# The last routing steps and block 1's queries, placed elsewhere in a fused two-layer kernel

## The chip, the cores and the metric

One core of a Trainium2 chip runs the whole program. Its engines work through instruction lists of their own and meet by semaphores: TensorE (PE, matmuls), VectorE (DVE), ScalarE (ACT), GpSimd (POOL), and SyncE (SP), which here only issues DMAs and waits. The metric is the time of one execution on the device in microseconds.

## The reference

Input is `x` of 2048 tokens by 256. Layer 0 is a state-space mixer whose output is gated by a quantised gated feed-forward network, with a residual. Layer 1, which the change touches, is

```
xn = layernorm(x)
q, k, v = xn Wq, xn Wk, xn Wv          # 16 query heads of 128, 4 key/value heads, rotary turn of q and k
s  = softmax(causal(q k^T / sqrt(128))) v, concatenated, times Wo
p  = softmax(xn gate^T)                # 64 experts
top 4 experts of each token, weights normalised to sum 1
moe = sum over the 4: weight * (silu(xn W1g) * (xn W1u)) W2
x  = x + s * silu(moe)
```

All is in float32. Products that need it are made of three matmuls of rounded parts: high by high, high by low, low by high.

## The kernel before, in words

**Layer 0** takes the tokens in four blocks of 512. At the end of each it makes the keys and values of layer 1, stores them, and the router's logits `lg`. The routing of a block (softmax, top 4, counts by expert) is done by VectorE during the next block; that of the last block stands alone behind layer 0, at 445 to 461 us.

**The last routing steps** follow on VectorE, from 462 us: the count of 128-row tiles by expert, one-hot arrays `oh` of the four choices of each token, and `rank`, each token's place in its expert's list. Then four products of `oh` and `rank` (`ohs`, line 1957, 128x1024 elements each), one reduction of them to `slotf` (line 1959), the cast to `slots` (line 1960), and the cast of `tile_expert`, the expert of each tile (lines 1962 and 1963). Each is a `step`, which counts the semaphore `route_dve` up to `N_ROUTE`.

**The scatter** stands on GpSimd, behind that count: 64 indirect DMAs (line 1513), each of which writes 128 rows of `xn1_rows` to the places in `scratch["slot_x"]` that one column of `slots` names. All later expert work reads `slot_x`.

**Attention** goes in 8 passes of two heads each, a pass in 16 tiles of 128 queries (`t` 0 to 15). In tile `t` TensorE turns the probabilities of tile `t` (line 992), makes the scores of tile `t+1` (line 957), multiplies probabilities by values (line 1006) and projects the output of tile `t-1` (line 1019); VectorE moves scores out of PSUM with the row's maximum (`move_scores`, line 1987), and makes the low part of the turned probabilities (`rest`, line 2042); ScalarE makes the exponential (line 1324) and the high part (line 1342). Work of a tile is issued on each engine in one order written out by hand, and an engine never passes a waiting instruction.

**Queries** are made for 512 tokens and one head at a time. TensorE multiplies (lines 917 to 919), ScalarE copies the product to `qraw` (line 1302), and one engine turns it by the rotary tables: `rotate`, six instructions (lines 509 to 521) with one buffer, so that ScalarE copies the next product only when the turn before is through (`q_ready`). Block 0 of pass 0 is turned by GpSimd ahead of the passes. In pass 0 block 1 is asked in tile 0 (head 0) and tile 1 (head 1), block 2 in tiles 5 and 6, block 3 in tiles 9 and 10. For tiles under `FEW` = 8 VectorE turns, otherwise GpSimd. The second query of block 1 (`LATE_QUERY` = 1) is the last work of tile 1 on TensorE, ScalarE and VectorE. Block 1 is first read by the scores of tile 4, made in tile 3.

**Late remainders**: `xn1l`, the low part of the normalised input, is made for blocks 2 and 3 by VectorE (line 1994) between the first two score moves and tile 0; TensorE waits for it only ahead of the queries of those blocks.

**Experts**: 96 tiles of 128 routed rows are spread over the passes by `TILE_AT`; in pass 0 tiles 0 to 8 have none, tiles 9 to 15 two each. At the end of tile 8 TensorE turns the rows of the first (`expert_turns`, line 1029), and there it waits for their load. SyncE issues the loads in order: keys, values and tables, then

```
sp.wait_ge(route_dve, N_ROUTE)
sp.sem_inc(sp_passed, 1)
load_wo(0)
sp.wait_ge(scattered, 16 * NT * TOP)
for j in range(RAW):
    load_tile(j, j)
```

so the first four tiles are loaded when all 64 scatters have landed. `load_tile` issues three DMAs: `w1T`, `w2T` and the rows `xr` (lines 612 to 614). The late columns of the rotary tables come by the same queue; ScalarE scales them (line 1298) ahead of the first exponential.

Of the kernel before, what the change touches and what calls it, by code (L numbers as in the profile page):

```python
# [13 lines left out]
U32 = mybir.dt.uint32  # L14
# [4 lines left out]
P = 128  # L19
# [72 lines left out]
def build(nc, a, scratch, out):  # L92
    ctx = ExitStack()
    with ctx:
# [46 lines left out]
        dskip = s0("dskip", [P, NH])  # L141
        normw = s0("normw", [P, NH])
        s_gu = s0("s_gu", [P, 2, MH])
        lg = s0("lg", [P, NT, E])
        idxf = s0("idxf", [P, NT, TOP])
        carry = s0("carry", [P, E])

        work = ExitStack()
        def sw(name, shape, dt=F32):
# [76 lines left out]
        route = ExitStack()  # L226
        def rt(name, shape, dt=F32):
            return sb(name, shape, dt, route)
        last_work = rt("last_work", [P, NC * D])
        oh = rt("oh", [P, NT, TOP, E])  # L230
        ohs = rt("ohs", [P, NT, TOP, E])
        rank = rt("rank", [P, NT, E])
        cnt_i = rt("cnt_i", [E, P], I32)
        tiles = rt("tiles", [E, P])
        ends = rt("ends", [E, 1])
        past = rt("past", [E, P])
        slotf = rt("slotf", [P, NT, TOP])
        rowf = rt("rowf", [1, P])
        route.close()
        l0.close()  # L240

# [290 lines left out]
        def _(sp):  # L532
# [126 lines left out]
                load_k(0, c)  # L659
                load_v(0, c)  # L660
            load_tables(slice(BLK, T))
            sp.wait_ge(route_dve, N_ROUTE)
            sp.sem_inc(sp_passed, 1)
            load_wo(0)

            sp.wait_ge(scattered, 16 * NT * TOP)
# [776 lines left out]
        def _(pool):  # L1443
# [61 lines left out]
            for i in range(HPP):  # L1505
                rotate(pool, nc.gpsimd, i, i, 0)

            pool.wait_ge(route_dve, N_ROUTE)
            pool.wait_ge(xn1_kept, 32)
            pool.wait_ge(slots_zeroed, 16 * (NSLOTS // (2 * P)))  # L1510
            for n in range(NT):
                for k in range(TOP):
                    pool.indirect_dma_start(
                        scratch["slot_x"][:, :], bass.IndirectOffsetOnAxis(slots[:, n * TOP + k:n * TOP + k + 1].bitcast(U32), 0),
                        xn1_rows[:, n, :], None).then_inc(scattered, 16)
            pool.wait_ge(tables_ready, 6)

            def attention_pass(p, kind):
                def gather(j):

                    if j == 0:
                        for x in range(2):
                            pool.wait_ge(moe_stored[x], 16 * NSLOT_TILES // 2)
                    if j >= GATHERS:
                        pool.wait_ge(mixed, j - GATHERS + 1)
                    for k in range(TOP):
                        at = MIX[j] * TOP + k
                        pool.indirect_dma_start(  # L1528
                            rows4[:, j % GATHERS, k, :], None, scratch["slot_y"][:, :],
                            bass.IndirectOffsetOnAxis(slots[:, at:at + 1].bitcast(U32), 0)).then_inc(gathered[j % GATHERS], 16)  # L1530

                def finish(n):

                    pool.wait_ge(x1_loaded, 16)
                    pool.wait_ge(gate_ready, MIX.index(n) + 1)
                    pool.wait_ge(s1_done, p * WPP + HPP * (n + 1) + AHEAD)
                    nc.gpsimd.tensor_tensor(s1[:, n, :], s1[:, n, :], mo[:, n, :], ALU.mult).then_inc(final_chain, 1)
                    pool.wait_ge(final_chain, FINISH.index(n) + 1)
                    nc.gpsimd.tensor_tensor(x1a[:, n, :], x1a[:, n, :], s1[:, n, :], ALU.add).then_inc(res_ready, 1)

                def store(n):

                    pool.wait_ge(ym_ready, n + 1)
                    pool.dma_start(scratch["slot_y"][bass.ds(n * P, P), :], ym[:, n % 2, :]).then_inc(moe_stored[n % 2], 16)  # L1544

                for t in range(NT):
                    tiles = tiles_at(p, t)
                    if kind == FIRST and t == FEW:

                        pool.wait_ge(scattered, 16 * NT * TOP)  # L1550
                    for n in tiles[:-1]:
                        store(n)
                    if kind == LAST and queries_at(kind, t):
                        asked = sum(len(GATHER_AT.get(x, ())) for x in range(t))
                        for x in range(min(asked, GATHERS)):
                            pool.wait_ge(gathered[x], 64 * ((asked - 1 - x) // GATHERS + 1))
                    for job in queries_at(kind, t) if not (kind == FIRST and t < FEW) else []:
                        rotate(pool, nc.gpsimd, query_no(p, job), job[1], job[2])
                    for n in tiles[-1:]:
                        store(n)  # L1560
                    for j in GATHER_AT.get(t, ()) if kind == LAST else ():
                        gather(j)
                    for n in FINISH_AT.get(t, ()) if kind == LAST else ():
                        finish(n)
# [9 lines left out]
        def _(dve):  # L1574
# [357 lines left out]
            def one_hot(ks):  # L1932

                for k in ks:
                    ins = V.tensor_tensor(oh[:, :, k, :], iota_e.unsqueeze(1).to_broadcast([P, NT, E]),
                                          idxf[:, :, k:k + 1].to_broadcast([P, NT, E]), ALU.is_equal)
                step(ins)

# [14 lines left out]
            V.scalar_tensor_tensor(rank[:, 0:old, :], ps[7][:, 0:E].unsqueeze(1).to_broadcast([P, old, E]), float(P), lg[:, 0:old, :], ALU.mult, ALU.add)  # L1953
            step(V.tensor_copy(rank[:, old:, :], ps[2][:, 0:NC * E].rearrange("p (n e) -> p n e", e=E)))
            step(V.scalar_tensor_tensor(rank[:, old:, :], ps[7][:, 0:E].unsqueeze(1).to_broadcast([P, NC, E]), float(P), rank[:, old:, :], ALU.mult, ALU.add))
            for k in range(TOP):
                ins = V.tensor_tensor(ohs[:, :, k, :], oh[:, :, k, :], rank[:], ALU.mult)
            step(ins)
            step(V.tensor_reduce(slotf[:], ohs[:], AX.X, ALU.add))
            step(V.tensor_copy(slots[:], slotf[:].rearrange("p n k -> p (n k)")))  # L1960
            dve.wait_ge(route_psum, ROUTE_JOBS)
            step(V.tensor_scalar(rowf[:], ps[6][0:1, P:2 * P], float(E - 1), None, ALU.min))
            step(V.tensor_copy(tile_expert[:], rowf[:]))
            assert n_route[0] == N_ROUTE, n_route[0]


            def query_weights(p):

# [17 lines left out]
                    dve.wait_ge(s_moved, p * NTURNS + n)  # L1986
                V.tensor_scalar(prob[:, w % 2, g * BLK:g * BLK + part.shape[1]], part, -1.0, m if g else None, ALU.mult, ALU.min, accum_out=m).then_inc(s_moved, 1)  # L1987

            for i in range(HPP):
                move_scores(0, i, 0)  # L1990
            for b in range(2, NPASS):
                tok = slice(b * BLK, (b + 1) * BLK)
                dve.wait_ge(xn1_hi, b + 1)
                V.tensor_tensor(xn1l[:, :, tok], xn1T[:, :, tok], xn1h[:, :, tok].bitcast(F32), ALU.subtract).then_inc(xn1_lo_late, 1)
            dve.wait_ge(tables_ready, 6)

            def diagonals(j):

# [13 lines left out]
            def attention_pass(p, kind):  # L2012
# [50 lines left out]
                for t in range(NT):  # L2063
# [28 lines left out]
                        move_scores(p, WPP, 0)  # L2092
                    if t == 1:
                        output_weights()
                    for job in queries_at(kind, t) if kind == FIRST and t < FEW and t != LATE_QUERY else []:
                        rotate(dve, V, query_no(p, job), job[1], job[2])

                    if own == 1:
# [15 lines left out]
                        move_scores(p, w1 + HPP, g)  # L2114
                    if t == NT - 1 and kind != LAST:
                        move_scores(p, WPP + 1, 0)
                    for job in queries_at(kind, t) if kind == FIRST and t == LATE_QUERY else []:
                        rotate(dve, V, query_no(p, job), job[1], job[2])
                if kind == LAST:
                    outputs_rest(NT - 1)  # L2120
                    add_heads(NT - 1)
# [15 lines left out]
R_CUM = NPASS * R_BLOCK  # L2137
R_TILES = R_CUM + 3
R_PAST = R_TILES + 3
N_ROUTE = R_PAST + 8  # L2140

INPUTS = ["L0_attn_u", "L0_attn_in_proj_w", "L0_attn_conv_w", "L0_attn_conv_b", "L0_attn_A_log", "L0_attn_dt_bias",
          "L0_attn_D_skip", "L0_attn_norm_w", "L0_attn_o_proj_w", "L0_ffn_wq_gate", "L0_ffn_s_gate", "L0_ffn_wq_up",
# [62 lines left out]
```

## Time and profile before

| | us |
|---|---|
| median of 3 runs | 2045.48 (2044.2 to 2045.96) |
| profiled execution | 2043.96 |
| its span, first to last instruction | 2041.9 |
| TensorE busy | 1902.5 |
| VectorE busy | 1389.9 |
| ScalarE busy | 1031.2 |
| GpSimd busy | 773.2 |
| mean granted TensorE clock | 0.976 of full |

Busy times overlap. The profiled execution is one more than the three runs, on the same program; the 2 us between it and its span lie ahead of the first and behind the last instruction. Layer 0 ends at about 445 us of the span, the first exponential of pass 0 starts at 486.92, pass 0's tile 9 at about 577.

### The profile page before, as it was taken

How to read it: one execution, taken by the hardware profiler on the slowest of the kernel's cores; microseconds unless marked ns; L12 is line 12 of the kernel's file. 1: busy time of each engine (PE TensorE's matmuls, PEld its weight loads, DVE VectorE, ACT ScalarE, POOL GpSimd, SP SyncE). 2: the span in 40 equal slices, each digit the busy share in tenths (PEclk: the TensorE clock that was granted, in tenths of full speed). 3: DMA queues.
4: the chain of work that ended last, by engine and by line, in shares of the span. 5: the costliest groups of instructions: out<-in, count | busy, mean ns of one | idle time of the engine just before them, and what ended most of it. 6: DMA issues, size and time to landing. Idle time of an engine off the chain costs nothing. (4 is left out here: it accounts for less than half of the span.)

```text
span 2041.9 us, 35304 instructions
## 1 busy us (share of the span) xinstructions
PE 1902.5 (93%) x12488; PEld 1678.1 (82%) x12488; DVE 1389.9 (68%) x3518; ACT 1031.2 (51%) x2094; POOL 773.2 (38%) x735
## 2 busy tenths in 40 slices
PE   6999999953899999999999999999999999999898
PEld 5778687833789889988998898889889988998797
DVE  6587777678767567666766676667666666756676
ACT  4353535342455555555555555555555555555444
POOL 2323222227742433333334323531433334236764
PEclk9999999976999999999999999999999999999999
DMA  7530403045332221251122114211211341111231
GB/s 278 194 134 1 134 1 124 1 142 180 103 107 67 70 74 45 61 154 56 45 61 81 47 56 124 80 45 56 66 56 45 87 128 53 48 45 42 62 113 44
DMA packets 126043, 168.88 MB, mean 83 GB/s; under 512 B 14880, under 2 KB 94512, under 8 KB 125616
## 3 DMA queue, kind: packets, MB, share of 16 engines
q1 hardware_dynamic: 112608, 132.92, 21.1%
q0 software_dynamic: 12448, 33.59, 4.9%
q8 instruction: 101, 1.65, 0.3%
q14 instruction: 70, 0.57, 0.1%
q10 hardware_dynamic: 816, 0.14, 0.1%
HBM read 101.58 MB, written 65.01 MB: 82 GB/s over the span
## 5 line engine op out<-in xcount | busy, mean ns | idle before, releaser
L2042 DVE TENSOR_TENSOR ptl<-score_banks,pth 128x512 fp32r<-128x512 f32 (+3 forms) x640 | 366.5, 606 | 375.7 <-ACT pth L1342 375.3
L1342 ACT ACTIVATE pth<-score_banks 128x512 fp32r<-128x512 f32 (+3 forms) x640 | 313.8, 531 | 268.9 <-PE score_banks L992 263.1
L1324 ACT ACTIVATE prob<-prob,negmax 128x128 f32<-128x128 f32 (+15 forms) x256 | 307.7, 1202 | 133.5 <-DVE prob L1987 132.8
L1006 PE MATMUL bank<-pth,vh 128*128 128x256 f32 x1088 | 313.3, 288 | 20.5 <-DVE ptl L2042 20.3
L992 PE MATMUL score_banks<-pack,prob 128*128 128x128 f32 x2176 | 305.4, 275 | 13.2 <-DVE ptl L2042 6.8
L1006 PE MATMUL bank<-pth,vl 128*128 128x256 f32 x1088 | 307.5, 283 | 0.0
L1006 PE MATMUL bank<-ptl,vh 128*128 128x256 f32 x1088 | 307.3, 282 | 0.0
L957 PE MATMUL score_banks<-kh,qh 128*128 128x512 f32 (+3 forms) x640 | 270.9, 423 | 27.3 <-DVE prob L1987 15.6
L1987 DVE TENSOR_SCALAR_CACHE_REDUCE prob<-score_banks,negmax 128x512 f32<-128x512 f32 (+3 forms) x384 | 248.8, 648 | 48.4 <-PE score_banks L959 15.1
L992 PEld LDWEIGHTS score_banks<-pack,prob 128*128 128x128 f32 x2176 | 250.1, 141 | 28.5 <-issue 7.3
L1544 POOL DMA_DIRECT2D scratch_slot_y<-ym x128 | 71.0, 555 | 511.5 <-ACT ym L1378 495.3
L957 PE MATMUL score_banks<-kl,qh 128*128 128x512 f32 (+3 forms) x640 | 235.5, 368 | 0.0
L957 PE MATMUL score_banks<-kh,ql 128*128 128x512 f32 (+3 forms) x640 | 234.8, 367 | 0.0
L1006 PEld LDWEIGHTS bank<-pth,vh 128*128 128x128 f32 x1088 | 205.4, 189 | 32.8 <-issue 22.4
L1006 PEld LDWEIGHTS bank<-ptl,vh 128*128 128x128 f32 x1088 | 206.1, 189 | 4.8
L1006 PEld LDWEIGHTS bank<-pth,vl 128*128 128x128 f32 x1088 | 206.0, 189 | 0.0
L1987 DVE TENSOR_SCALAR_CACHE_REDUCE prob<-score_banks 128x512 f32<-128x512 f32 (+3 forms) x256 | 161.9, 633 | 64.6 <-PE score_banks L959 52.4
L509 POOL TENSOR_TENSOR qswap<-qraw,rope 64x512 f32<-64x512 f32 x60 | 77.4, 1291 | 315.1 <-ACT qraw L1302 307.2
L957 PEld LDWEIGHTS score_banks<-kh,qh 128*128 128x128 f32 x640 | 121.9, 191 | 51.3 <-DVE prob L1987 23.8
L1036 PE MATMUL bank<-xT,w1T 128*96 128x128 f32 x1024 | 135.0, 275 | 8.3 <-ACT xT L1366 8.3
L957 PEld LDWEIGHTS score_banks<-kh,ql 128*128 128x128 f32 x640 | 121.4, 190 | 19.7
L957 PEld LDWEIGHTS score_banks<-kl,qh 128*128 128x128 f32 x640 | 123.0, 192 | 13.4
(400 smaller groups left out, 3797.2 us busy)
## 6 DMA issues: line engine op xcount, KB each, us to landing
w1T<-in_L_ffn_gate_up_proj SPq DMA_DIRECT2D x128, 192.0 KB, 2.5
scratch_slot_x<-zero SPq DMA_DIRECT2D x64, 256.0 KB, 2.1
xr<-scratch_slot_x SPq DMA_DIRECT2D x128, 128.0 KB, 3.0
scratch_slot_y<-ym POOLq DMA_DIRECT2D x128, 128.0 KB, 2.9
w2T<-in_L_ffn_down_proj SPq DMA_DIRECT2D x128, 96.0 KB, 2.5
scratch_khi<-khi SPq DMA_DIRECT2D x16, 256.0 KB, 2.8
scratch_klo<-klo SPq DMA_DIRECT2D x16, 256.0 KB, 2.4
scratch_vhi<-vhi SPq DMA_DIRECT2D x4, 1024.0 KB, 5.7
```

The source lines that it names most:

```text
L509: ops.tensor_tensor(qswap[0:H2, :], qraw[H2:, :], sinq[H2:, tok], ALU.mult).then_inc(q_chain, 1)
L957: last = nc.tensor.matmul(bk, part[:, i, t // 4 % 2, q], k[:, keys], start=(x == 0), stop=(g < t // 4 and x == 2), skip_group_check=True)
L992: last = nc.tensor.transpose(bk[:, x * P:(x + 1) * P], prob[:, w % 2, b * P:(b + 1) * P], ident)
L1006: last = nc.tensor.matmul(ps[OB][:, 0:HPP * P], v[:, b, :], pt[:, b].rearrange("p i q -> p (i q)"), start=(b == 0 and x == 0), stop=(b == ...
L1036: last = nc.tensor.matmul(ps[MB][0:EI, g * P:(g + 1) * P], w1T[:, n % RAW, k, g, :], xT[:, k, :], start=(k == 0), stop=(k == KD - 1))
L1324: nc.scalar.activation(row, row, ACT.Exp, bias=negmax[:, w % 2:w % 2 + 1], scale=-1.0, accum_out=rowsum[:, t % 4, i:i + 1]).then_inc(p_rea ...
L1342: nc.scalar.activation(pth[:, 4 * g:4 * g + n, i, :], turn_bank(w, g)[:, 0:n * P].rearrange("p (b q) -> p b q", q=P), ACT.Copy).then_inc(p ...
L1544: pool.dma_start(scratch["slot_y"][bass.ds(n * P, P), :], ym[:, n % 2, :]).then_inc(moe_stored[n % 2], 16)
L1987: V.tensor_scalar(prob[:, w % 2, g * BLK:g * BLK + part.shape[1]], part, -1.0, m if g else None, ALU.mult, ALU.min, accum_out=m).then_inc( ...
L2042: V.tensor_tensor(ptl[:, at, i, :], turn_bank(w, g)[:, 0:n * P].rearrange("p (b q) -> p b q", q=P), pth[:, at, i, :].bitcast(F32), ALU.sub ...
```

## The change

The last routing steps are split. `tile_expert` is made first, then the first score move. The products of one-hot and rank stay ahead of the second score move but are written in place, in two arrays `oh_a` and `oh_b` of two choices each instead of `oh` and `ohs`; the reduction becomes two of half the size (`route_sums`), one at the end of tile 0 and one at the end of tile 1 on VectorE, with the cast to `slots` behind the second. Block 1's two queries are turned by GpSimd instead of VectorE, and the scatter (now a function, `scatter_rows`) moves behind them on GpSimd, to the head of tile 2. The late remainders go from the front of tile 0 to the ends of tiles 2 and 3, VectorE's wait for the late tables to tile 5, and SyncE no longer waits for the routing before it loads the first output weights. Buffers that are shared in place with other stages are laid out anew, so that the halves still needed in tiles 0 and 1 lie clear of what those tiles write. What is computed is the same.

```diff
--- before.py
+++ after.py
@@ -141,9 +141,9 @@
         dskip = s0("dskip", [P, NH])
         normw = s0("normw", [P, NH])
         s_gu = s0("s_gu", [P, 2, MH])
-        lg = s0("lg", [P, NT, E])
         idxf = s0("idxf", [P, NT, TOP])
         carry = s0("carry", [P, E])
+        lg = s0("lg", [P, NT, E])
 
         work = ExitStack()
         def sw(name, shape, dt=F32):
@@ -226,16 +226,18 @@
         route = ExitStack()
         def rt(name, shape, dt=F32):
             return sb(name, shape, dt, route)
-        last_work = rt("last_work", [P, NC * D])
-        oh = rt("oh", [P, NT, TOP, E])
-        ohs = rt("ohs", [P, NT, TOP, E])
+        last_work = rt("last_work", [P, 704])
         rank = rt("rank", [P, NT, E])
+        rt("gap_to_s1", [P, (77920 - 71808) // 4])
+        oh_a = rt("oh_a", [P, NT, 2, E])
         cnt_i = rt("cnt_i", [E, P], I32)
         tiles = rt("tiles", [E, P])
         ends = rt("ends", [E, 1])
         past = rt("past", [E, P])
         slotf = rt("slotf", [P, NT, TOP])
         rowf = rt("rowf", [1, P])
+        rt("gap_to_pth", [P, (94304 - 88448) // 4])
+        oh_b = rt("oh_b", [P, NT, 2, E])
         route.close()
         l0.close()
 
@@ -659,8 +661,6 @@
                 load_k(0, c)
                 load_v(0, c)
             load_tables(slice(BLK, T))
-            sp.wait_ge(route_dve, N_ROUTE)
-            sp.sem_inc(sp_passed, 1)
             load_wo(0)
 
             sp.wait_ge(scattered, 16 * NT * TOP)
@@ -1505,15 +1505,18 @@
             for i in range(HPP):
                 rotate(pool, nc.gpsimd, i, i, 0)
 
-            pool.wait_ge(route_dve, N_ROUTE)
-            pool.wait_ge(xn1_kept, 32)
-            pool.wait_ge(slots_zeroed, 16 * (NSLOTS // (2 * P)))
-            for n in range(NT):
-                for k in range(TOP):
-                    pool.indirect_dma_start(
-                        scratch["slot_x"][:, :], bass.IndirectOffsetOnAxis(slots[:, n * TOP + k:n * TOP + k + 1].bitcast(U32), 0),
-                        xn1_rows[:, n, :], None).then_inc(scattered, 16)
             pool.wait_ge(tables_ready, 6)
+
+            def scatter_rows():
+
+                pool.wait_ge(route_dve, N_ROUTE)
+                pool.wait_ge(xn1_kept, 32)
+                pool.wait_ge(slots_zeroed, 16 * (NSLOTS // (2 * P)))
+                for n in range(NT):
+                    for k in range(TOP):
+                        pool.indirect_dma_start(
+                            scratch["slot_x"][:, :], bass.IndirectOffsetOnAxis(slots[:, n * TOP + k:n * TOP + k + 1].bitcast(U32), 0),
+                            xn1_rows[:, n, :], None).then_inc(scattered, 16)
 
             def attention_pass(p, kind):
                 def gather(j):
@@ -1545,6 +1548,8 @@
 
                 for t in range(NT):
                     tiles = tiles_at(p, t)
+                    if kind == FIRST and t == LATE_QUERY + 1:
+                        scatter_rows()
                     if kind == FIRST and t == FEW:
 
                         pool.wait_ge(scattered, 16 * NT * TOP)
@@ -1554,7 +1559,7 @@
                         asked = sum(len(GATHER_AT.get(x, ())) for x in range(t))
                         for x in range(min(asked, GATHERS)):
                             pool.wait_ge(gathered[x], 64 * ((asked - 1 - x) // GATHERS + 1))
-                    for job in queries_at(kind, t) if not (kind == FIRST and t < FEW) else []:
+                    for job in queries_at(kind, t) if not (kind == FIRST and 2 <= t < FEW) else []:
                         rotate(pool, nc.gpsimd, query_no(p, job), job[1], job[2])
                     for n in tiles[-1:]:
                         store(n)
@@ -1932,7 +1937,7 @@
             def one_hot(ks):
 
                 for k in ks:
-                    ins = V.tensor_tensor(oh[:, :, k, :], iota_e.unsqueeze(1).to_broadcast([P, NT, E]),
+                    ins = V.tensor_tensor((oh_a, oh_b)[k // 2][:, :, k % 2, :], iota_e.unsqueeze(1).to_broadcast([P, NT, E]),
                                           idxf[:, :, k:k + 1].to_broadcast([P, NT, E]), ALU.is_equal)
                 step(ins)
 
@@ -1953,16 +1958,25 @@
             V.scalar_tensor_tensor(rank[:, 0:old, :], ps[7][:, 0:E].unsqueeze(1).to_broadcast([P, old, E]), float(P), lg[:, 0:old, :], ALU.mult, ALU.add)
             step(V.tensor_copy(rank[:, old:, :], ps[2][:, 0:NC * E].rearrange("p (n e) -> p n e", e=E)))
             step(V.scalar_tensor_tensor(rank[:, old:, :], ps[7][:, 0:E].unsqueeze(1).to_broadcast([P, NC, E]), float(P), rank[:, old:, :], ALU.mult, ALU.add))
-            for k in range(TOP):
-                ins = V.tensor_tensor(ohs[:, :, k, :], oh[:, :, k, :], rank[:], ALU.mult)
-            step(ins)
-            step(V.tensor_reduce(slotf[:], ohs[:], AX.X, ALU.add))
-            step(V.tensor_copy(slots[:], slotf[:].rearrange("p n k -> p (n k)")))
             dve.wait_ge(route_psum, ROUTE_JOBS)
             step(V.tensor_scalar(rowf[:], ps[6][0:1, P:2 * P], float(E - 1), None, ALU.min))
             step(V.tensor_copy(tile_expert[:], rowf[:]))
-            assert n_route[0] == N_ROUTE, n_route[0]
-
+
+            def route_products():
+
+                for k in range(TOP):
+                    hot = (oh_a, oh_b)[k // 2][:, :, k % 2, :]
+                    ins = V.tensor_tensor(hot, hot, rank[:], ALU.mult)
+                step(ins)
+
+            def route_sums(half):
+
+                step(V.tensor_reduce(slotf[:, :, 2 * half:2 * half + 2], (oh_a, oh_b)[half][:], AX.X, ALU.add))
+
+            def route_slots():
+
+                step(V.tensor_copy(slots[:], slotf[:].rearrange("p n k -> p (n k)")))
+                assert n_route[0] == N_ROUTE, n_route[0]
 
             def query_weights(p):
 
@@ -1986,13 +2000,15 @@
                     dve.wait_ge(s_moved, p * NTURNS + n)
                 V.tensor_scalar(prob[:, w % 2, g * BLK:g * BLK + part.shape[1]], part, -1.0, m if g else None, ALU.mult, ALU.min, accum_out=m).then_inc(s_moved, 1)
 
-            for i in range(HPP):
-                move_scores(0, i, 0)
-            for b in range(2, NPASS):
+            move_scores(0, 0, 0)
+            route_products()
+            move_scores(0, 1, 0)
+
+            def late_rest(b):
+
                 tok = slice(b * BLK, (b + 1) * BLK)
                 dve.wait_ge(xn1_hi, b + 1)
                 V.tensor_tensor(xn1l[:, :, tok], xn1T[:, :, tok], xn1h[:, :, tok].bitcast(F32), ALU.subtract).then_inc(xn1_lo_late, 1)
-            dve.wait_ge(tables_ready, 6)
 
             def diagonals(j):
 
@@ -2092,7 +2108,9 @@
                         move_scores(p, WPP, 0)
                     if t == 1:
                         output_weights()
-                    for job in queries_at(kind, t) if kind == FIRST and t < FEW and t != LATE_QUERY else []:
+                    for job in queries_at(kind, t) if kind == FIRST and 2 <= t < FEW else []:
+                        if t == 5:
+                            dve.wait_ge(tables_ready, 6)
                         rotate(dve, V, query_no(p, job), job[1], job[2])
 
                     if own == 1:
@@ -2114,8 +2132,12 @@
                         move_scores(p, w1 + HPP, g)
                     if t == NT - 1 and kind != LAST:
                         move_scores(p, WPP + 1, 0)
-                    for job in queries_at(kind, t) if kind == FIRST and t == LATE_QUERY else []:
-                        rotate(dve, V, query_no(p, job), job[1], job[2])
+                    if kind == FIRST and t < 2:
+                        route_sums(t)
+                    if kind == FIRST and t == 1:
+                        route_slots()
+                    if kind == FIRST and 2 <= t < NPASS:
+                        late_rest(t)
                 if kind == LAST:
                     outputs_rest(NT - 1)
                     add_heads(NT - 1)
@@ -2137,7 +2159,7 @@
 R_CUM = NPASS * R_BLOCK
 R_TILES = R_CUM + 3
 R_PAST = R_TILES + 3
-N_ROUTE = R_PAST + 8
+N_ROUTE = R_PAST + 9
 
 INPUTS = ["L0_attn_u", "L0_attn_in_proj_w", "L0_attn_conv_w", "L0_attn_conv_b", "L0_attn_A_log", "L0_attn_dt_bias",
           "L0_attn_D_skip", "L0_attn_norm_w", "L0_attn_o_proj_w", "L0_ffn_wq_gate", "L0_ffn_s_gate", "L0_ffn_wq_up",

```

## Rows read from the trace of the kernel before

**Rows 1.** The page, engine table: busy us (share of the span) xinstructions.

```profile
PE 1902.5 (93%) x12488; PEld 1678.1 (82%) x12488; DVE 1389.9 (68%) x3518; ACT 1031.2 (51%) x2094; POOL 773.2 (38%) x735
```

**Rows 2.** Windows by stage: stretch, length, busy time (xinstructions) by engine, TensorE's clock.

```profile
540.00:577.40 37.40, 31.18 (x199) 27.73 (x198) 24.92 (x62) 15.53 (x30) 22.63 (x23) 0.93 0.33 109
...
600.00:700.00 100.00, 99.33 (x730) 92.70 (x728) 63.68 (x170) 56.06 (x115) 27.91 (x30) 1.00 0.23 67
```

**Rows 3.** Timeline of TensorE behind tile 8: start, duration, instruction, idle before.

```profile
577.38 0.40 PE L1029 MATMUL bank<-pack,xr 128*128 128x128 f32 x2
```

**Rows 4.** Waits of SyncE's queue, 480 to 660 us: total, times, longest.

```profile
SPq L610 <- DMA scratch_slot_x<-rows,slots: 84.2, 1, 84.2
```

**Rows 5.** Timeline of SyncE's queue.

```profile
486.41 0.38 SPq L606 DMA_DIRECT2D wdiag<-in_L_attn_Wo  x1
...
572.98 0.42 SPq L614 DMA_DIRECT2D xr<-scratch_slot_x  x1
```

**Rows 6.** The xr tile, 572 to 573.9 us: landing of its one load.

```profile
DMA to landing us min/median/max: 2.7/2.7/2.7
```

**Rows 7.** Groups of instructions on GpSimd, 480 to 575 us: busy, mean, idle.

```profile
L1513 POOL DMA_INDIRECT scratch_slot_x<-rows,slots x64 | 63.8, 997 | 25.8 <-issue 19.2 <-DVE tile_expert L1963 6.6
```

**Rows 8.** Timeline of GpSimd.

```profile
468.79 1.69 POOL L509 TENSOR_TENSOR qswap<-qraw,rope 64x512 f32<-64x512 f32 x1 [0.77 <-ACT qraw L1302]
...
477.86 2.12 POOL L521 TENSOR_TENSOR ql<-qsum,qh 128x512 fp32r<-128x512 f32 x1
...
486.61 1.13 POOL L1513 DMA_INDIRECT scratch_slot_x<-rows,slots  x1 [6.62 <-DVE tile_expert L1963]
...
491.94 1.39 POOL L1513 DMA_INDIRECT scratch_slot_x<-rows,slots  x1 [0.30 <-issue]
...
568.65 0.96 POOL L1513 DMA_INDIRECT scratch_slot_x<-rows,slots  x1 [0.30 <-issue]
...
585.39 1.28 POOL L509 TENSOR_TENSOR qswap<-qraw,rope 64x512 f32<-64x512 f32 x1 [2.06 <-ACT qraw L1302]
...
591.63 1.28 POOL L521 TENSOR_TENSOR ql<-qsum,qh 128x512 fp32r<-128x512 f32 x1
```

**Rows 9.** Timeline of VectorE.

```profile
473.38 7.68 DVE L1957 TENSOR_TENSOR ohs<-oh,rank 128x1024 f32<-128x1024 f32 x4
...
481.10 4.42 DVE L1959 TENSOR_REDUCE slotf<-ohs 128x64 f32<-128x4096 f32 x1
...
487.01 2.36 DVE L1994 TENSOR_TENSOR xn1l<-xn1T,xn1h 128x1024 fp32r<-128x1024 f32 x2
...
496.22 0.29 DVE L2042 TENSOR_TENSOR ptl<-score_banks,pth 128x128 fp32r<-128x128 f32 x1
...
502.85 0.48 DVE L2034 SCALAR_TENSOR_TENSOR s<-bank,rowinv,s 128x256 f32<-128x256 f32 x1
...
508.44 0.69 DVE L521 TENSOR_TENSOR ql<-qsum,qh 128x512 fp32r<-128x512 f32 x1
```

**Rows 10.** Timeline of ScalarE.

```profile
480.78 2.86 ACT L1298 ACTIVATE rope<-rope 128x1536 f32<-128x1536 f32 x2 [12.07 <-DMA rope<-in_sin]
...
486.92 0.40 ACT L1324 ACTIVATE prob<-prob,negmax 128x128 f32<-128x128 f32 x1 [3.28 <-DVE prob L1987]
...
491.18 0.60 ACT L1302 ACTIVATE qraw<-bank 128x512 f32<-128x512 f32 x1 [2.92 <-PE bank L919]
...
504.34 0.60 ACT L1302 ACTIVATE qraw<-bank 128x512 f32<-128x512 f32 x1 [2.12 <-PE bank L919]
```

**Rows 11.** Timeline of TensorE in tiles 0 and 1.

```profile
491.45 0.22 PE L959 MATMUL score_banks<-maskneg,identr 128*128 128x128 f32 x1
...
496.65 0.55 PE L1006 MATMUL bank<-pth,vh 128*128 128x256 f32 x1 [4.99 <-DVE ptl L2042]
...
503.90 0.40 PE L919 MATMUL bank<-xn1h,wql 128*128 128x512 f32 x1
```

**Rows 12.** Windows behind a wait: columns as in group 2.

```profile
496.60:500.40 3.80, 3.75 (x15) 3.70 (x15) 1.23 (x5) 2.15 (x8) 2.89 (x4) 0.50 0.30 104
```

## The prediction

> **What bounds the kernel now.** I read four views in this order: the engine table of the page, the windows by stage, the timelines of TensorE and of SyncE's queue around the first expert tile, and last the timelines of GpSimd, VectorE and ScalarE around the start of the attention passes. The table gives TensorE 93% of the span [rows 1]. The windows show that this is nearly all in what follows the first half of pass 0: from 600 to 700 us TensorE is busy 99.33 of 100 us, while from 540 to 577.4 it is busy 31.18 of 37.40 [rows 2]. So a delay met at about 577 us can't be made up behind it, and a microsecond gained before it is a microsecond at the end only if nothing else holds TensorE at that place.
>
> What stands at that place is the first expert tile. TensorE turns its rows at 577.38, with no idle time noted ahead of it [rows 3]. These rows come from a DMA on SyncE's queue, which waits 84.2 us in one piece for the scatter of the routed rows [rows 4], issues the load of tile 0's rows at 572.98 [rows 5], and has them 2.7 us later [rows 6]: landed at 575.7. TensorE came 1.7 us after that. That is all the room the scatter has. The scatter is 64 indirect DMAs on GpSimd, 997 ns of GpSimd's time each and 0.30 us of issue between them [rows 7]; the first goes at 486.61, the last at 568.65 and ends at 569.61: 83.0 us [rows 8]. It is paced by GpSimd, not by the transfers, which land 2.4 us after. In the kernel before, two chains therefore reach 577 us almost together: tiles 0 to 8 of pass 0, and scatter, load, tile 0. The change shortens the one and moves the start of the other.
>
> **Tiles 0 to 8.** Between the routing's rank and the first scores VectorE now does the products (7.68 us), one reduce (4.42) and some small casts, and after two score moves both late remainders (2.36) [rows 9]. The change leaves only the products ahead of the second score move. They still run beside GpSimd's turn of head 1 of block 0, so I leave them at 7.68 and start them some 1.2 us later, behind the tile table and the first move: to 482.3 at most. By then ScalarE isn't free: it scales the late half of the tables from 480.78 for 2.86 us [rows 10]. The first exponential starts at 483.6 instead of 486.92: 3.3 us won, not the 8 or so that leave VectorE.
>
> In tile 0 VectorE turned the query of head 0 before it moved the second head's scores; ScalarE had copied that query at 491.18 and VectorE's next remainder of head 1 came at 496.22 [rows 9, 10]. Without that turn the second head's chain is: scores finished at 491.67 [rows 11], less 3.3, that is 488.4; a move of 0.4, the copy on ScalarE 0.3, the remainder at 489.4. TensorE's value products, at 496.65 before [rows 11], start at about 489.6: 7 us earlier. In tile 1 the second turn on VectorE, whose last instruction ended at 509.13 [rows 9], leaves the path too, so tile 2 is 10 to 11 us early. The half reduces fit where VectorE waits: the first, 2.2 us from 489.7, ends before tile 1's scores come at 492; the second, 2.2 us, stands behind tile 0's heads, whose last add ended at 503.33 [rows 9], less 7 is 496.3; with the cast the slots are known at 498.8. The two late remainders (1.2 us each) fall into tiles 2 and 3, of which nothing is asked before tile 5. So TensorE would be at the end of tile 8 near 567.
>
> **The scatter.** It now stands on GpSimd behind both turns of block 1, at the head of tile 2. ScalarE copies the first of these queries at 491.18 less 3.3, that is 487.9, and GpSimd starts at 488.5. A turn is six instructions. In the row of tile 9 it lasts from 585.39 to 592.91: 7.5 us, beside VectorE's score moves and remainders. Head 1 of block 0, beside VectorE's products, took from 468.79 to 479.98: 11.2 us [rows 8]. These are the two ends; most of VectorE's work in tiles 0 and 1 is like that of tile 9, so I take 8.5: to 497.0. The second query is TensorE's last work in tile 1, ended at 504.30 [rows 11], less 7.05 is 497.25, and ScalarE's copy of it, which also waits for the first turn, goes then and takes 0.60 [rows 10]: 497.9. The second turn, at 8.4 (tile 2's late remainder runs beside its last instructions), ends at 506.3. With 0.3 of issue the scatter begins at 506.6, and the slots have then been waiting for 7.8 us. That is 20.0 us later than 486.61.
>
> The scatter itself gets a little shorter. Its usual step is 0.96 plus 0.30; beside VectorE's turn of block 1 single ones took 1.39 [rows 8], and the mean of 997 ns with 19.2 of issue is 2.4 us above 64 quiet ones. About four disturbed patches stand in the timeline, two of them gone now: 1.0 us less. The load behind it is as before.
>
> A row and a rule bear on the turns. The rows: the same GpSimd instruction class took 2.12 us beside VectorE's products and 1.28 beside its work out of PSUM [rows 8]. The Trainium skill, page "SBUF — State Buffer", section "SBUF: two separate sides", says that VectorE and GpSimd share a port pair as an exclusive lock, taken by a VectorE instruction with two SBUF inputs or in a two-port mode. The trace agrees for the products, with two SBUF inputs each (2.12 against 1.28); no row stands a lone reduce beside a turn. By the rule the half reduces, with one SBUF input, would not lengthen the turns, and the scatter would start at about 506; were a reduce to block as the products do, it would be nearer 509.
>
> **Sum.** Scatter start +20.0, scatter length −1.0, the room of 1.7 used up: TensorE goes on at tile 0 17.3 us later than 577.38, at 594.7, after standing for some 27 us. After standing it is slowly clocked: behind the 5.0 us wait before the value products the granted clock was 0.50 (1.2 GHz) from 496.6 to 500.4 [rows 11, 12], and it was 1.00 (2.4 GHz) in the unbroken work from 600 to 700 [rows 2]. Such a stretch of 3.8 us loses half of itself; I put +1.7 on it, between 0 and 1.9. Behind that TensorE is busy 99% and everything moves along. Together +19.0 us. The profiled execution took 2043.96 us (span 2041.9), so 2063.0 by its own time; the median of the runs is 2045.48, 1.5 higher, and the forecast is 2064.5.
>
> Removed or moved at no price: SyncE's wait for the routing before the output weights. Its load was issued at 486.41 [rows 5] and goes at about 472 now, still 20 us before its use; behind it in that queue stands only the scatter wait. If it slowed the tables' transfer in front of it, ScalarE's scaling would slide, at most by the transfer of 256 KB, under 1 us. VectorE's wait for the tables is put off to tile 5 and is met long before.
>
> **Bounds.** Below: turns of 7.5 with nothing beside them, the slow clock of tile 1 gone since TensorE no longer stands 5 us there (1 us or more), no slow stretch behind the long wait: first turn to 496.0, copy to 496.9, second turn to 504.4, the scatter at 504.7, the sum +18.1 − 1.5 − 1.7 = +14.9. The slots alone would allow the scatter at 499.1, which is the floor for any faster turns: +12.5 − 1.5 − 1.7 = +9.3, and up to +11 with the slow stretch. Above: both turns at 11.2, the first to 499.7, the copy to 500.3, the second to 511.5: scatter at 511.8, sum +25.2 − 0.5 − 1.7 + 1.9 = +24.9.
>
> **Rivals.** (1) The first tile doesn't hold TensorE, and the kernel is faster. The mechanism would be a scatter that runs quicker in its new place, so that its last row is down before TensorE is through tile 8. It decides at about 567: the first rows of tile 0 landed 89.1 us after the scatter's first issue (575.7 less 486.61), so from 506.6 the chain would have to shrink to 60, which is less than 64 times 0.96 of GpSimd's own time. If it did, the 10 us won in tiles 0 to 8 would remain: 2035.5. For it: GpSimd's instructions do vary. Against it: 0.96 is the floor in the undisturbed rows. 5%. (2) The gain and the delay nearly cancel, between 2041 and 2050: a scatter that waits only for the slots and a faster resumption, with turns of under 4 us. No row has one under 7.5. 4%. (3) The turns are disturbed throughout, as head 1 of block 0 was; by the upper bound 2070. For it: VectorE has more work in tiles 0 and 1 than before the change. Against it: little of that reads two tiles of SBUF. 17%. (4) Slower by 10 to 14 us, the floor above, 2055.5 to 2060: queries asked earlier than I think. 12%.
>
> **Chances.** The forecast with its own range of 2060 to 2068 has 62%; with (3) and (4) that is 0.91 for slower by over 0.2% (4 us, about what a measurement of this kernel tells from no change), 0.04 within it, 0.05 faster. The range from 2056 to 2071 leaves out (1), (2), and the tails of (3) and (4).
>
> **What would show it.** GpSimd's first scatter issue near 506.6, right behind the last instruction of its second block 1 turn, and not behind VectorE's slots cast, which comes some 8 us sooner; the first exponential at 483.6; TensorE standing 25 us or more in one piece before it turns tile 0's rows, released by the DMA; from there the same busy share as before. The prediction is wrong if TensorE has no long wait there, if the scatter starts before 500, or if 64 issues take under 75 us.

## The result and the profile after

The changed kernel takes 2062.26 us (median of 4 runs, 2061.01 to 2064.56) against 2044.84 for the kernel before on the same chip: +17.4 us. The ratio of the runs is 1.0094, or 19.2 us, with a 95% interval of 1.0082 to 1.0106, that is 16.8 to 21.7 us; the medians lie within it. The forecast was 2064.5, or +19.0. The profiled execution took 2064.56 (span 2062.5), 20.6 over the profiled one of before.

GpSimd's timeline of the changed kernel (start, duration, instruction, idle before it and its cause), to be held against [rows 8]:

```profile
488.47 1.26 POOL L511 TENSOR_TENSOR qswap<-qraw,rope 64x512 f32<-64x512 f32 x1 [9.41 <-ACT qraw L1302]
...
494.91 1.29 POOL L523 TENSOR_TENSOR ql<-qsum,qh 128x512 fp32r<-128x512 f32 x1
498.38 1.28 POOL L511 TENSOR_TENSOR qswap<-qraw,rope 64x512 f32<-64x512 f32 x1 [2.17 <-ACT qraw L1302]
...
505.36 1.27 POOL L523 TENSOR_TENSOR ql<-qsum,qh 128x512 fp32r<-128x512 f32 x1
506.79 1.13 POOL L1517 DMA_INDIRECT scratch_slot_x<-rows,slots  x1 [0.16 <-issue]
...
588.11 0.96 POOL L1517 DMA_INDIRECT scratch_slot_x<-rows,slots  x1 [0.30 <-issue]
```

The scatter starts right behind the second turn of block 1, at 506.79 instead of 486.61: 20.2 us late. It ends at 589.07, after 82.3 us instead of 83.0. What hangs on it is seen on SyncE's queue (waits, then timeline) and on the xr tile, to be held against [rows 4 to 6]:

```profile
SPq L612 <- DMA scratch_slot_x<-rows,slots: 118.4, 1, 118.4
```

```profile
592.44 0.42 SPq L616 DMA_DIRECT2D xr<-scratch_slot_x  x1
```

```profile
DMA to landing us min/median/max: 2.5/2.5/2.5
```

So the rows of the first expert tile are down at 594.9 ("tile 0's rows" below are always these). TensorE's timeline at the end of tile 8, against [rows 3]:

```profile
566.26 0.22 PE L959 MATMUL score_banks<-maskneg,identr 128*128 128x128 f32 x1
594.95 0.69 PE L1029 MATMUL bank<-pack,xr 128*128 128x128 f32 x2 [28.46 <-DMA xr<-scratch_slot_x]
595.42 1.92 PE L992 MATMUL score_banks<-pack,prob 128*128 128x128 f32 x8
...
599.26 0.39 PE L957 MATMUL score_banks<-kl,qh 128*128 128x512 f32 x1
```

TensorE was through tile 8 at 566.48, 11.1 us earlier than before (its last instruction there began at 577.33, now at 566.26), and then stood for 28.46 us. The same view of before has no idle time at that instruction. The windows show what comes behind the wait. Their columns are those of [rows 2]: stretch, length, busy time of TensorE, of its weight loads, of VectorE, ScalarE and GpSimd, then TensorE's granted clock, the DMA engines' busy share and GB/s.

```profile
566.60:594.90 28.30, 0.00 (x0) 0.00 (x0) 0.50 (x3) 0.00 (x0) 17.27 (x18) 0.53 0.32 104
594.90:598.90 4.00, 3.95 (x19) 3.96 (x20) 1.38 (x2) 1.58 (x3) 0.00 (x0) 0.50 0.71 207
...
620.00:720.00 100.00, 99.30 (x730) 92.59 (x728) 63.83 (x171) 56.36 (x117) 28.22 (x30) 1.00 0.23 65
```

Apart from 0.50 us on VectorE, the only engine at work in the wait is GpSimd, with the rest of the scatter. For 4 us after it the granted clock is 0.50 (1.2 GHz). What this costs is read from the same instructions in the kernel before:

```profile
577.62 1.04 PE L992 MATMUL score_banks<-pack,prob 128*128 128x128 f32 x8
...
579.60 0.39 PE L957 MATMUL score_banks<-kl,qh 128*128 128x512 f32 x1
```

The eight turns of the probabilities behind tile 0 take 1.92 us instead of 1.04. The second score matmul behind them starts at 599.26, before at 579.60: 19.66 late, of which 17.57 is tile 0's start and 2.1 the clock. From 620 on TensorE is as busy as it was.

### The profile page after: what moved, and what is told of

It reads as the page before. It is cut to its first block and busy times, and to the rows that moved or that the text cites. A ratio compares the mean times of both kernels' runs of the same rounds, so it can differ in the third digit from the quotient of the medians.

```text
span 2062.5 us, 35308 instructions
## 1 busy us (share of the span) xinstructions
PE 1909.2 (93%) x12488; PEld 1684.1 (82%) x12488; DVE 1384.4 (67%) x3507; ACT 1031.9 (50%) x2094; POOL 786.9 (38%) x747
```

## The experiments

The theory: the end is set by the scatter's start and length, because TensorE waits for tile 0's rows; all that the change wins in tiles 0 to 8 is lost in that wait. The rivals: the moved work costs the time by itself, or something else than the scatter ends near 595. All runs were timed in rounds beside the kernel before.

**e1 and e2, a shorter scatter.** In both kernels the scatter stops after 42 of 64 issues, so the rows of the other 22 are left out, and both waits for it count to that (one of them is shown):

```diff
-                    for k in range(TOP):
+                    for k in range(TOP) if n * TOP < 40 else range(2) if n * TOP == 40 else ():
...
-            sp.wait_ge(scattered, 16 * NT * TOP)
+            sp.wait_ge(scattered, 16 * 42)
```

> The changed kernel with 42 of the 64 scatters; the rows of the other 22 are left out, so their slots stay zero. Theory (the scatter's end holds TensorE at tile 0): 22 issues of 1.26 us less, 27.8 us, bring tile 0's rows down from 594.9 to about 567, where TensorE is through tile 8 (566.5). The wait of 28.5 us falls under 2 us, the stretch at half clock behind it goes too: 2062 less 28 to 30, 2032 to 2034.5. Rival (the moved work itself costs the time: turns on GpSimd in the way of VectorE, the two reduces, the late remainders): all of that is still there, the time stays above 2050.

> The kernel before with 42 of the 64 scatters, the other 22 left out as in the run beside it. Theory: in the kernel before tile 0's rows were down 1.7 us ahead of TensorE, so a shorter scatter gives nothing: within 2 us of before, 2043 to 2047. Rival (the scatter held the kernel before as well, and the change only moved it): faster by more than 4 us.

Measured: e1 2034.95 us, e2 2043.13, before beside them 2044.5. e1 is 0.996 of before (0.9946 to 0.9974), e2 0.9997 (0.9988 to 1.0007). TensorE's timeline of e1 at tile 0:

```profile
567.23 0.44 PE L1029 MATMUL bank<-pack,xr 128*128 128x128 f32 x2 [0.91 <-DMA xr<-scratch_slot_x]
```

Of 28.46 us of wait 0.91 are left, and 27 us of time are gone, while every other part of the change is still in the kernel: the moved work costs nothing that can be seen at the end. In the kernel before the same shortening gives nothing. The median of e1 lies 0.5 us above what was expected; the two executions that were profiled differ by 30.8.

**e3, the turns on GpSimd alone.** The kernel before, with `scatter_rows` at the head of tile 2 and block 1 turned by GpSimd; routing steps, late remainders and SyncE's waits as before:

```diff
+                    if kind == FIRST and t == LATE_QUERY + 1:
+                        scatter_rows()
...
-                    for job in queries_at(kind, t) if not (kind == FIRST and t < FEW) else []:
+                    for job in queries_at(kind, t) if not (kind == FIRST and 2 <= t < FEW) else []:
```

> The kernel before with one part of the change alone: block 1's two queries turned by GpSimd, the scatter behind them; routing steps, remainders and SyncE as before. Theory (end set by the scatter's start): no 3 us gain of the first exponential, first turn from about 491.8, second copied at about 500.5, scatter from about 509; tile 0's rows at about 597.5, 20 us behind 577.4, with 1.9 us of half clock: 2065 to 2069, and a wait of 25 us or more before tile 0. Rival (the loss comes from the split routing steps and the remainders in tiles 0 to 3): near before or faster, 2036 to 2047, since VectorE only loses work.

Measured: 2066.61 us, 1.0115 (1.0098 to 1.0132). GpSimd's first scatter, then TensorE at tile 0:

```profile
509.59 1.13 POOL L1517 DMA_INDIRECT scratch_slot_x<-rows,slots  x1 [0.17 <-issue]
```

```profile
597.19 0.69 PE L1029 MATMUL bank<-pack,xr 128*128 128x128 f32 x2 [28.01 <-DMA xr<-scratch_slot_x]
```

This one part reproduces the whole loss, and with VectorE's routing steps untouched.

**e6, the spread routing steps alone.** The changed kernel with block 1 turned by VectorE and the scatter called at the front of the pass, so that it waits for the slots only:

```diff
-                    if kind == FIRST and t == LATE_QUERY + 1:
+                    if kind == FIRST and t == 0:
                         scatter_rows()
...
+                    for job in queries_at(kind, t) if kind == FIRST and t == LATE_QUERY else []:
+                        rotate(dve, V, query_no(p, job), job[1], job[2])
```

> The changed kernel with block 1's queries turned by VectorE again (the second behind the slots) and the scatter issued as soon as the slots are there: the spread routing steps alone. Theory: first turn on VectorE puts tile 1 and the slots 3.7 us later than in the changed kernel, at about 503.3, scatter at 503.8 instead of 506.8; tile 0's rows at 592.5, 15 us behind before's 577.4, 2.1 us of half clock: 2060 to 2064. Rival (only the turns on GpSimd ahead of the scatter cost anything, the spread is a gain of its own): 2036 to 2044.

Measured: 2057.14 us, before beside it 2042.97: 1.0067 (1.005 to 1.0084). That is 3 us under the range expected. The scatter starts at 502.36, not 503.8, in an execution whose layer 0 ended 1.2 us earlier (the load of the first query weights is issued at 443.94, in the kernel before at 445.18); and the kernel before was 1.9 us quicker in these rounds than in those of the changed kernel:

```profile
502.36 1.13 POOL L1517 DMA_INDIRECT scratch_slot_x<-rows,slots  x1 [24.50 <-DVE slots L1978]
```

```profile
589.81 0.69 PE L1029 MATMUL bank<-pack,xr 128*128 128x128 f32 x2 [13.64 <-DMA xr<-scratch_slot_x]
```

The direction is clear: also the spread alone is a loss, since it makes the slots late. Either part pushes the scatter behind the place where it was just in time.

**e7, half of e1's cut.** The changed kernel with 53 of 64 scatters (the edit of e1 with 52, 1 and 53).

> The changed kernel with 53 of the 64 scatters, the rows of the other 11 left out. Theory (one microsecond of scatter is one at the end while TensorE waits for it): 11 issues of 1.26 us, 13.9 us less; the wait before tile 0 falls from 28.5 to about 14.6, the half clock behind it stays: 2046.5 to 2050.5. Rival (the wait is followed by slack that gives part of it back): less than 10 us faster than the changed kernel.

Measured: 2051.49 us, 10.8 under the changed kernel and 1 us above the range. The wait before tile 0 is 13.86 us, where about 14.6 was expected:

```profile
583.11 0.69 PE L1029 MATMUL bank<-pack,xr 128*128 128x128 f32 x2 [13.86 <-DMA xr<-scratch_slot_x]
```

Tile 0 started 11.8 us earlier than in the changed kernel's profile, not 13.9, because this execution's scatter began at 509.06, 2.3 later; 1.6 of that lie ahead of the passes (first query weights at 446.69 against 445.11). Span and tile 0's start moved by 11.2 and 11.8 us, so the span followed tile 0's start close to one for one. The times alone don't exclude the rival of under 10 us: against the kernel before in their own rounds, the medians of the changed kernel and of e7 lie 17.4 and 8.5 us higher, 8.9 apart, while the ratios are some 11.7 apart.

**e4 and e5, the expert tiles later.** In both kernels the first expert tile moves from tile 9 to tile 11, ten expert tiles stay in pass 0 and four go to passes 3 to 6 (there are 128 expert tiles in all, as `TILE_AT` sums to, and not 96); the query of tile 9 is turned by VectorE, as GpSimd may still scatter (`TURN` is 10):

```diff
-        TILE_AT = [[0] * 9 + [2] * 7] + [[1] * 12 + [2] * (2 + (p < 3)) + [1] * (2 - (p < 3)) for p in range(1, NAP - 1)] + [[1] * 4 + [0] * 12]
+        TILE_AT = [[0] * 11 + [2] * 5] + [[1] * 12 + [2] * 3 + [1] for p in range(1, NAP - 1)] + [[1] * 4 + [0] * 12]
...
-                    for job in queries_at(kind, t) if kind == FIRST and 2 <= t < FEW else []:
+                    for job in queries_at(kind, t) if kind == FIRST and 2 <= t < TURN else []:
```

> The changed kernel with the first expert tile in tile 11 instead of tile 9 (ten expert tiles in pass 0 instead of 14, the four others in passes 3 to 6), and the query of tile 9 turned by VectorE, since GpSimd still scatters. Theory: TensorE has two more tiles of attention, some 25 us, ahead of the place where it needs tile 0's rows at 595; the wait of 28.5 us and the half clock go, the turn on VectorE gives back 2 to 3: 2032 to 2038, 7 to 12 us faster than before. Rival (tile 0's wait hides something else that ends near 595, or the shifted expert tiles cost as much in later passes): 2045 or more.

> The kernel before with the same shift of the expert tiles as in e4 (first tile in tile 11, query of tile 9 turned by VectorE) and nothing else. Theory: no wait stood before tile 0 in the kernel before, so there is nothing to win; VectorE's turn in tile 9 holds TensorE for 2.6 us as in e4: 2045 to 2049. Rival (the gain of e4 is the shift of the expert tiles itself, not the change): 2037 or less.

Measured: e4 2037.26 us, 0.9969 of before (0.9957 to 0.9982); e5 2045.25, 1.0013 (1.0003 to 1.0023). TensorE's waits of e4 from 560 to 660 us (engine, line, whom it waits for: total, times, longest):

```profile
PE bank L1007 <- DVE ptl L2059: 2.6, 1, 2.6
PE score_banks L958 <- DVE prob L2002: 0.2, 1, 0.2
```

The scatter starts as late as in the changed kernel (506.81), but TensorE's matmuls no longer wait for it:

```profile
592.66 0.42 SPq L617 DMA_DIRECT2D xr<-scratch_slot_x  x1
```

```profile
595.29 0.44 PE L1030 MATMUL bank<-pack,xr 128*128 128x128 f32 x2
```

There is no room left in this meeting: the load took 2.6 us, so the rows were down at 595.26, and TensorE's weight load had waited 0.3 us for them. By this a shift of one tile would have left part of the wait; no run shows it. The 2.6 us of the first wait are VectorE's turn in tile 9 (572.36 to 576.51). e5 shows that the shift by itself wins nothing, so the gain of e4 is what is left of the change's 11.1 us in tiles 0 to 8.

**e8 and e9, all turns on GpSimd.** In e8 the scatter goes in three pieces (11, 23 and 30), each waited for before the next turns, with blocks 2 and 3 turned by GpSimd between them; the first expert tile stands in tile 15.

```diff
+            SCATTER_AT = {2: (0, 11), 9: (11, 34), 11: (34, 64)}
...
+                    if kind == FIRST and t in SCATTER_AT:
+                        scatter_rows(*SCATTER_AT[t])
...
-                    for job in queries_at(kind, t) if not (kind == FIRST and 2 <= t < FEW) else []:
+                    for job in queries_at(kind, t):
```

> A version made from what the runs showed: the changed kernel, all turns of pass 0 on GpSimd, the scatter in three pieces around those of blocks 2 and 3 (each piece waited for before the next turn), the first expert tile in tile 15. Theory: the two turns of block 2 on VectorE held TensorE 3.5 and 2.6 us and the one of e4 in tile 9 another 2.6; these 8.7 us go, tile 0's rows come at about 631 while TensorE needs them at about 643: 2026 to 2031. Rival (GpSimd's turns come late between the scatters, TensorE waits for the queries, and the denser expert tiles of the later passes cost): 2035 or more.

Measured: 2060.65 us, 1.0088 (1.0071 to 1.0104): a clear miss. TensorE stood again, 33.8 us in one piece, but not at tile 0: it waited for probabilities. ScalarE's waits from 580 to 660 us name the place, SyncE's timeline the reason:

```profile
ACT wqh L1294 <- DMA wq<-in_L_attn_Wq: 35.5, 1, 35.5
```

```profile
624.87 0.35 SPq L614 DMA_DIRECT2D w1T<-in_L_ffn_gate_up_proj  x1
...
632.57 0.39 SPq L605 DMA_DIRECT2D wq<-in_L_attn_Wq  x1
```

ScalarE rounds pass 1's query weights in tile 12, and their load stands in SyncE's order behind the wait for the scatter and the first tile loads. In the changed kernel it was issued at 599.21, early enough for tile 12. I had moved the scatter's end past that without counting who stands behind the wait. e9 loads them ahead of it:

```diff
             load_wo(0)
+            sp.wait_ge(wq_lo, 1)
+            sp.sem_inc(sp_passed, 1)
+            load_wq(1)
+            next_outputs(0)
 
             sp.wait_ge(scattered, 16 * NT * TOP)
```

(with both loads taken out of the loop for pass 0).

> e8 with pass 1's query and output weights loaded ahead of SyncE's wait for the scatter, nothing else. Theory: e8's one wait of 35.5 us was ScalarE's for these query weights, whose load stood behind the scatter wait and four tile loads in SyncE's queue; with the load ahead of it TensorE goes through tiles 12 to 14 (some 40 us) while the scatter ends, and 34 us and 2 us of half clock go: 2024 to 2029, 14 us or more faster than before. Rival (e8 is slow by its denser expert tiles or by the turns between the scatters as well): 2035 or more, with a new wait in tiles 5 to 15.

Measured: 2024.39 us (2022.17 to 2026.5), before beside it 2041.66: 0.9911 (0.9894 to 0.9927). It is faster than both kernels. Of TensorE's waits in e9 from 480 to 660 us these are the first three of eight, the first two from the pass's start and the third from 539 to 563; none is for rows of an expert tile:

```profile
PE score_banks L996 <- ACT prob L1328: 3.4, 1, 3.4
PE bank L1023 <- DVE wol L2077: 2.8, 1, 2.8
PE score_banks L961 <- DVE prob L2008: 2.3, 3, 1.2
```

Tile 0's rows, issued at 627.45 and down 2.4 us later, lie ready for 13 us before TensorE turns them:

```profile
642.91 0.39 PE L1033 MATMUL bank<-pack,xr 128*128 128x128 f32 x2
```

## Why the prediction held, and where it was off

**The main step**: that the scatter had 1.7 us of room and would now hold TensorE. The 28.46 us released by the DMA show it (27 forecast), e1 and e2 confirm it by taking a third of the scatter away in both kernels, e4 by putting off the need for it.

**The scatter's start** came at 506.79, forecast 506.6, from terms that were off against each other. The turns lasted from 488.47 to 496.20 and from 498.38 to 506.63: 7.7 and 8.25 us, where 8.5 and 8.4 stood in the sum. The first turn's error did not count, as it ended ahead of TensorE's second query in the sum and in the trace. That query was copied 0.45 us later than forecast, at 497.70: in tile 1 TensorE waited 1.1 us for the low part of the output weights, before 0.5. The second turn and the issue behind it gave back 0.15 us each. ScalarE's timeline and VectorE's:

```profile
483.27 0.38 ACT L1324 ACTIVATE prob<-prob,negmax 128x128 f32<-128x128 f32 x1
...
497.70 0.60 ACT L1302 ACTIVATE qraw<-bank 128x512 f32<-128x512 f32 x1 [2.12 <-PE bank L919]
```

```profile
489.24 2.27 DVE L1974 TENSOR_REDUCE slotf<-oh_a 128x32 f32<-128x2048 f32 x1
...
493.23 1.13 DVE L2070 TENSOR_TENSOR wol<-wdiag,woh 128x512 fp32r<-128x512 f32 x1
...
498.93 0.78 DVE L1978 CAST slots<-slotf 128x64 int32<-128x64 f32 x1
```

The first exponential at 483.27 (forecast 483.6) won 3.65 us, where 3.3 was forecast, and not more, since ScalarE was scaling the tables until then. The slots were known at 499.71 (forecast 498.8), 7 us before GpSimd could use them: the cast took 0.78 where it took 0.20 before. The first reduce took 2.27, barely over half of 4.42, and GpSimd's turn beside it ran at 1.26 to 1.28 an instruction; the second, for most of which GpSimd stood idle, took 2.28. The low part of the output weights, made from two SBUF inputs, went from 0.68 to 1.13. The Trainium skill, page "SBUF — State Buffer", section "SBUF: two separate sides", has a reduce of one input out of the lock on the port pair that VectorE and GpSimd share, and the trace agrees.

**Mis-sized terms.** The scatter got 0.7 us shorter, not 1.0. The load of tile 0's rows took 2.5 us, where it was taken as 2.7 as before. The clock behind the wait cost 2.1 us, not 1.7, with the stretch at 0.50 lasting 4 us, about as in [rows 12]; TensorE was busy 3.95 of these 4.00 us, so it lost half of them.

**The total.** At tile 0 the sum was 17.3 and the trace has 17.57; with the clock 19.0 and 19.7. The profiled execution ends 0.9 us later still, in the last pass: the last output weights are issued at 1683.7 against 1664.2, 19.5 late, the last expert tile's rows are turned at 1872.2 against 1852.9, 19.3 late, and the span is 20.6 longer. What took longer there is not known. The medians say 17.4, below the sum and within the interval. Executions differ by more than what separates these figures: the load of the first query weights, behind layer 0, whose work is the same in all these kernels, was issued between 442.65 and 446.69 us. So the mechanism is shown to the microsecond in one pair of profiles, and that the forecast lies within 2 us of the median is in part luck.

**One step that I had wrong in kind**: "behind it in that queue stands only the scatter wait", said of SyncE. Behind the scatter wait stand pass 1's query and output weights too. In the changed kernel that costs nothing, as tile 12 comes later; in e8 it held ScalarE for 35.5 us and TensorE for 33.8.

**The rivals.** (1) needed a scatter quicker than GpSimd's 0.96 us an issue; of the 64 steps none was shorter than 0.96 and 0.30, and eight were longer, by up to 0.85. (2) needed turns of under 4 us; they took 7.7 and 8.25. (3), turns disturbed as in block 0, did not happen: the products stayed at 1.26 to 1.29 and only the casts were longer. (4) would have had the queries earlier; the first came within 0.2 us of the forecast, the second 0.45 later.

## What to carry to other kernels

Before work is moved ahead of a long chain that is paced by its issues, as this scatter is, look for the place where the chain's end is awaited and how much room it has there: here 1.7 us of room decided over a move of 20. Two chains that arrive together must be moved together, so when the work before a meeting point gets shorter, move the point (e4) or the start of the other chain as well. And when a wait in an in-order queue ends later, list everything that stands behind it in that queue, not only what it was put there for (e8 and e9).

## What the runs showed of the hardware that was not expected

A small cast on VectorE with one SBUF input (`slots`, 64 elements a row) took 0.78 us in the changed kernel and 0.20 before. In the changed kernel it began at 498.93, inside a GpSimd instruction that ran from 498.38 to 499.66, and ended 0.05 us behind it; in e1, e6 and e7, where it began while GpSimd stood idle, it took 0.20 again. A reduce of 2048 elements a row kept its length beside GpSimd's turn (2.27).

GpSimd's cast in a turn took 1.38 us where it began while VectorE made a product of two SBUF tiles or a late remainder, 0.85 where it began inside the low part of the output weights (493.23 to 494.36), and 0.61 undisturbed, as in e8's later turns. In the changed kernel's turns of block 1 no product of GpSimd began inside such an instruction, and all stayed at 1.26 to 1.29. Products are not spared: in e3 one began inside the low part of the output weights (496.89 to 497.86) and took longer too:

```profile
497.39 1.62 POOL L516 TENSOR_TENSOR qsum<-qsum,qswap 128x512 f32<-128x512 f32 x1
```

In these rows the instruction that began second is the longer one. No run changed the order of two such instructions alone, so that it is the order that decides is argued and not shown.
